# The sign-weight layers of the last stage, computed by pairs of groups with the units on the partitions in the first two layers

**Profiler page.** One profiled execution on the slowest core, in us unless ns is written; L12 is line 12 of the kernel. 1 busy time (PEld: TensorE's weight loads), 2 busy tenths in 40 slices (PEclk: granted clock), 3 DMA queues, 4 the chain that ended last, 5 costly groups with the idle time before them and its releaser, 6 DMA issues.

```text
span 2462.2 us, 92259 instructions
## 1 busy us (share of the span) xinstructions
PE 2311.8 (94%) x42096; PEld 1734.0 (70%) x42096; DVE 1529.6 (62%) x3088; ACT 815.6 (33%) x1703; POOL 169.2 (7%) x210
## 2 busy tenths in 40 slices
PE   5999999999699999799999999999999999999998
PEld 3666666666466666678878878787888787676766
DVE  5667666777556556466767676667667676433332
ACT  2344444443232232223332232333333322333333
POOL 1011110111112111000000000000000000000000
PEclk8999999999799999999999999999999999999999
DMA  4111211111243443131322232322313223222211
GB/s 142 31 47 52 79 33 50 51 50 55 85 137 127 154 143 109 39 104 63 104 87 88 87 101 74 99 68 86 105 62 104 87 87 100 74 83 70 79 52 53
DMA packets 103909, 203.30 MB, mean 83 GB/s; under 512 B 7393, under 2 KB 10977, under 8 KB 103265
## 3 DMA queue, kind: packets, MB, share of 16 engines
q1 hardware_dynamic: 103520, 197.39, 24.7%
HBM read 159.62 MB, written 37.75 MB: 80 GB/s over the span
## 4 chain that ended last, share of the span: by engine, by line
PE 78%; DVE 12%; issue 5%; ACT 3%; DMA 1%; SPq 0%; POOL 0%; DVEq 0%; ACTq 0%; POOLq 0%
PE ps L617 13%; PE ps L1708 13%; PE ps L391 9%; PE ps L1644 9%; PE ps L1005 8%; PE ps L304 4%; PE ps L1658 4%; PE ps L1018 4%; PE ps L405 2%; PE ps L336 2%; PE ps L1034 2%; PE ps L1059 2%; PE ps L1693 1%; PE ps L1988 1%; PE ps L320 1%
## 5 line engine op out<-in xcount | busy, mean ns | idle before, releaser
L1644 PE MATMUL ps<-qaT,wq 128*128 128x256 f32 x2560 | 335.4, 284 | 21.7 <-DVE qf L1815 10.7
L1644 PEld LDWEIGHTS ps<-qaT,wq 128*128 128x128 f32 x2560 | 312.4, 189 | 54.1 <-issue 23.1
L1708 PE MATMUL ps<-wvo,oT 128*128 128x512 f32 x1024 | 268.4, 402 | 1.1 <-ACT oT L1795 1.1
L391 PE MATMUL ps<-x,wm 32*32 32x508 f32 x7168 | 255.8, 598 | 2.7 <-issue 1.0
L1708 PEld LDWEIGHTS ps<-wvo,oT 128*128 128x128 f32 x1024 | 185.3, 190 | 43.8 <-issue 9.5
L1005 PE MATMUL ps<-wqkv_parts,yTs 128*128 128x512 f32 x768 | 200.7, 411 | 5.0 <-DVE v_ctxh L1170 4.5
L1815 DVE TENSOR_TENSOR qf<-ps,rope_turned 128x512 f32<-128x512 f32 x256 | 163.0, 678 | 44.2 <-PE ps L1644 44.2
L391 PEld LDWEIGHTS ps<-x,wm 32*32 32x32 f32 x7168 | 108.6, 103 | 102.9 <-issue 79.5
L1005 PEld LDWEIGHTS ps<-wqkv_parts,yTs 128*128 128x128 f32 x768 | 144.1, 194 | 47.8 <-issue 14.9
L1801 ACT ACTIVATE scores<-scores,rms 128x256 f32<-128x256 f32 x128 | 58.1, 501 | 319.3 <-DVE scores L1843 319.1
L617 PE MATMUL ps<-w_parts,yTs 128*128 128x138 f32 (+1 forms) x768 | 148.8, 347 | 4.0 <-DVE yTs L535 2.8
(11 more groups left out here) (231 smaller groups left out, 3639.2 us busy)
## 6 DMA issues: line engine op xcount, KB each, us to landing
wvo_low<-wvo_low SPq DMA_DIRECT2D x64, 1024.0 KB, 5.6
x_after<-xres SPq DMA_DIRECT2D x96, 256.0 KB
xin<-x_after SPq DMA_DIRECT2D x24, 1024.0 KB, 5.9
xres<-x_after SPq DMA_DIRECT2D x96, 256.0 KB
xin<-x SPq DMA_DIRECT2D x8, 1024.0 KB, 10.5
xres<-x SPq DMA_DIRECT2D x32, 256.0 KB
latent_stage<-w_o SPq DMA_DIRECT2D x8, 1024.0 KB, 5.5
out<-xres SPq DMA_DIRECT2D x32, 256.0 KB
```

The costliest lines, as they stand in the source:

```text
L391: mm = nc.tensor.matmul(k.pc[b * S:(b + 1) * S, g, EDGE:D - EDGE], k.wm[rows, b, near, :], k.x2[rows, b, at:at + IN], start=near == 0, sto ...
L1644: mm = nc.tensor.matmul(k.pb[:, 2 + kind, j * T2:(j + 1) * T2], lhsT, rhs, start=m == 0, stop=m == len(factors) - 1)
L1708: mm = nc.tensor.matmul(k.pb[:, g, :], l.oT[:, int(kind == 1), g, hp, :], l.wvl[:, hp, :] if kind == 2 else l.wvo[:, 4 * c + hp, :], start ...
```

**Timings so far.**

| what | value |
| --- | --- |
| time, median of 3 runs | 2462.79 us (2458.5 to 2466.09) |
| the profiled execution's own time | 2464.24 us |
| its span | 2462.2 us |
| PE busy, whole span | 2311.8 us (94%) |
| DVE busy, ACT busy | 1529.6 us (62%), 815.6 us (33%) |
| PE busy in each stretch of 50 us from 2150 to 2400 | 50.00 us |
| DVE, ACT busy in the stretch 2200 to 2250 | 19.01 us, 16.89 us |
| first dense matmul of the signs stage begins | 2112.20 us |
| wait of PE before the matmuls of the second and third layer, all groups | 6.1 us, ended by the copy into hT |
| eight dense matmuls of 512 columns, start to the start of what follows | 1.85 to 1.97 us |
| four transposes, start to the start of further transposes (2391.80 to 2392.23) | 0.43 us |
| VectorE's eviction of 128x640 in WA, twice a supergroup | 818 ns each |
| mean granted clock of TensorE | 0.983 |

**Reference program.**

```python
def conn_dense(kernel, x):
    w = jnp.where(kernel, jnp.asarray(1.0, x.dtype), jnp.asarray(-1.0, x.dtype))
    return x @ w

def ei_dense(x, kernel, scale, p):
    ne = round(x.shape[-1] * p)
    xx = jnp.concatenate([x[..., :ne], -p / (1.0 - p) * x[..., ne:]], axis=-1)
    return scale * conn_dense(kernel, xx)

def _L1_ffn_ref(x, k0, s0, k1, s1, k2, s2):      # p = 0.8
    h = jax.nn.relu(s0 * conn_dense(k0, x)) * 2.0
    h = jax.nn.relu(ei_dense(h, k1, s1, 0.8)) * 2.0
    return ei_dense(h, k2, s2, 0.8)

x = x + _L0_attn_ref(_L0_cond_ref(x, cond_512, ...), ...)
x = x + _L0_ffn_ref(_L0_cond2_ref(x, cond_512, ...), ...)
x = x + _L1_attn_ref(_L1_cond_ref(x, cond_512, ...), ...)
x = x + _L1_ffn_ref(_L1_cond2_ref(x, cond_512, ...), L1_ffn_k0, L1_ffn_s0, ...)
```

**Patch.** Two groups (256 tokens) go through the first two layers together. The weights' tile is now the stationary operand and the activations move, 256 columns at a time, so the output has 128 units on the partitions and two such unit blocks in each of two banks of pb. It is in the form that the next layer wants; relu goes to hid, ScalarE copies the high part into hT, and VectorE subtracts for the low part, all by bank. B2 and B4 are gone. B1 is done at even steps, B3 at odd ones, and B5 as before for each group, two steps behind, with the slots of the convolution at "1" and "2".

```diff
@@ -112,7 +112,7 @@
-    SIGNS: ("B3", "B4", "B5"),
+    SIGNS: ("B5", "L5"),
 }
 def parts(name, lo, hi):
...
 
-LAST = {"L2": "B2", "LE": "BE", "L3": "B3", "LM": "VM"}
+LAST = {"L2": "B2", "LE": "BE", "L3": "B3", "LM": "VM", "L5": "B5"}
 
...
 EXPERTS_PE = ("1", "B2", "B1", "3", "B3", "WL", "2", "BB")
-SIGNS_PE = ("1", "B3", "B1", "B4", "2", "B5", "B2")
+EVEN_SIGNS = ("1", "B1", "B5", "2")
+ODD_SIGNS = ("1", "B3", "B5", "2")
...
              fill(ODD_LATENT, (), ("CT",)) + NEXT_LATENT),
-    SIGNS: (fill(SIGNS_PE, ("C1",), ("WA", "EA")), fill(SIGNS_PE, ("WB", "EB"), ("CT", "EC")),
-            fill(SIGNS_PE, ("Y.0",), ("Y.1",)), fill(SIGNS_PE, ("Y.2",), ("CT",))),
+    SIGNS: (fill(EVEN_SIGNS, ("C1",), ("WA", "EA")), fill(ODD_SIGNS, ("WB", "EB"), ("CT", "EC")),
+            fill(EVEN_SIGNS, ("Y.0",), ("Y.1",)), fill(ODD_SIGNS, ("Y.2",), ("CT",)), ("B5", "L5")),
 }
...
              fill(EVEN_LATENT_ACT, (), ("Y",)), fill(ODD_LATENT_ACT)),
-    SIGNS: (("C1", "B3", "B4", "B1", "B2"), ("WB", "B3", "B4", "B1", "CT", "CU", "B2"),
-            ("B3", "B4", "B1", "B2"), ("Y", "B3", "B4", "B1", "CT", "CU", "B2")),
+    SIGNS: (("C1", "B1"), ("WB", "B3", "CT", "CU"), ("B1",), ("Y", "B3", "CT", "CU"), ()),
 }
 EVEN_ATTN_DVE = ("B1q", "B2", "B1k", "1", "BE", "2", "B3.0", "B3.1", "B1v", "B1w", "3", "WE")
...
-    SIGNS: (("C1", "B4", "WA", "EA", "B5", "B2"), ("EB", "B4", "CT", "EC", "CU", "B5", "B2"),
-            ("B4", "B5", "B2"), ("Y", "B4", "CT", "CU", "B5", "B2")),
+    SIGNS: (("C1", "B1", "B5", "WA", "EA"), ("EB", "B5", "B3", "CT", "EC", "CU"), ("B1", "B5"),
+            ("Y", "B5", "B3", "CT", "CU"), ("B5", "L5")),
 }
 POOL_ORDER = {
     ATTN: (("XE", "B3"), ("C1", "WV", "B3"), ("B3",), ("B3",), ("XE", "B3", "L3")),
     EXPERTS: (("B3", "XE"), ("B3", "C1", "WV"), ("B3",), ("B3",)),
     LATENT: (("XE",), ("C1", "WV"), (), ()),
-    SIGNS: (("XE",), ("C1", "WV"), (), ()),
+    SIGNS: (("XE",), ("C1", "WV"), (), (), ()),
 }
 
...
         kind = "conv" if name in CONV_SLOTS else "late" if name in LATE[phase] else "main"
-        lag = 0 if kind != "late" else 1 if phase != ATTN or name in LAST else 2
-        if kind in want and t >= lag:
+        lag = 0 if kind != "late" else 2 if phase in (ATTN, SIGNS) and name not in LAST else 1
+        if kind in want and t - lag >= phase * GROUPS:
             out.append((LAST.get(name, name), int(part) if part else None, phase, t - lag))
 
     if t == 0:
@@ -228,7 +228,7 @@
             add(main, entry, ("conv", "late", "main"))
     else:
         between = []
-        for entry in order[late][4 if late == ATTN else k]:
+        for entry in order[late][4 if late in (ATTN, SIGNS) else k]:
             if entry[0] == "+":
                 between.append(entry[1:])
...
         act.wait_ge(k.y_turned, n + 1)
-        act.wait_ge(k.b1_done, max(n - 1, 0))
+        if n >= 3 * GROUPS + 2:
+            act.wait_ge(k.units_done, 4 * ((n - 3 * GROUPS) // 2) - 2)
+        else:
+            act.wait_ge(k.b1_done, max(n - 1, 0))
         nc.scalar.copy(k.yTs[:, 0, g, :, :].rearrange("p c t -> p (c t)"), k.pc[:, 2 + g, :]
                        ).then_inc(k.yT_high, 1)
...
     s.w = sb("wsign", [P, 3, 1, KC, D], F32R)
-    s.hid = sb("hid", [P, D])
-    s.hT = sb("hT", [P, 2, KC, P], F32R)
+    s.hid = sb("hid", [P, KC, T2])
+
+    sb = Region(nc, k, k.base, 32768, 49152)
+    s.hT = [sb(f"hT_{layer}", [P, 2, KC, T2], F32R) for layer in range(2)]
 
     s.raw = Region(nc, k, k.base, WORK - 10240, WORK)("raw", [P, 3, KC, D // 4], mybir.dt.int32)
...
 
+def hidden_layer(nc, k, s, layer, xT, low):
+
+    for bank in range(2):
+        for xpart in range(2):
+            if xpart == 1 and bank == 0:
+                low()
+            for j in range(2):
+                units = slice((2 * bank + j) * P, (2 * bank + j + 1) * P)
+                for c in range(KC):
+                    mm = nc.tensor.matmul(k.pb[:, bank, j * T2:(j + 1) * T2],
+                                          s.w[:, layer, 0, c, units], xT(xpart, c),
+                                          start=xpart + j + c == 0, stop=xpart == 1 and c == KC - 1,
+                                          skip_group_check=True)
+        mm.then_inc(k.units_done, 1)
+    return mm
+
+
 def signs_tensor(pe, nc, k, s, slot, n):
     g = n - 3 * GROUPS
+    p = g // 2
     if slot == "B1":
         if g == 0:
             pe.wait_ge(k.w_ready, 2 + KC)
             pe.wait_ge(k.out_ready, n)
-        pe.wait_ge(k.yT_high, n + 1)
-        pe.wait_ge(k.hid_ready, 2 * g - 1 if g else 0)
-        dense_split(nc, k.pb[:, 0, :], k.yTs[:, :, n % 2, :, :], s.w[:, 0, :, :, :], SIGNED,
-                    lambda: pe.wait_ge(k.yT_low, n + 1)).then_inc(k.b1_done, 1)
-    if slot in ("B2", "B4"):
-        layer = 0 if slot == "B2" else 1
-        pe.wait_ge(k.hid_ready, 2 * g + layer + 1)
-        pe.wait_ge(k.hT_low, 2 * g + layer)
-        for c in range(KC):
-            mm = nc.tensor.transpose(k.pb[:, 3, c * P:(c + 1) * P], s.hid[:, c * P:(c + 1) * P],
-                                     k.ident[:, :])
-        mm.then_inc(k.hid_turned, 1)
-    if slot in ("B3", "B5"):
-        layer = 1 if slot == "B3" else 2
-        pe.wait_ge(k.hT_high, 2 * g + layer)
-        if slot == "B3":
-            pe.wait_ge(k.hid_ready, 2 * g)
-            if g == 0:
-                pe.wait_ge(k.w_ready, NW)
-        if slot == "B5":
-            pe.wait_ge(k.out_ready, n)
-        dense_split(nc, k.pb[:, layer, :], s.hT, s.w[:, layer, :, :, :], SIGNED,
-                    lambda: pe.wait_ge(k.hT_low, 2 * g + layer)
-                    ).then_inc(k.dense2_done if slot == "B3" else k.dense3_done, 1)
+        pe.wait_ge(k.yT_high, n + 2)
+        pe.wait_ge(k.hid_ready, 4 * p)
+        hidden_layer(nc, k, s, 0, lambda xpart, c: k.yTs[:, xpart, :, c, :],
+                     lambda: pe.wait_ge(k.yT_low, n + 2))
+    if slot == "B3":
+        if p == 0:
+            pe.wait_ge(k.w_ready, NW)
+        pe.wait_ge(k.hid_ready, 4 * p + 2)
+        pe.wait_ge(k.hT_high, 4 * p + 2)
+        hidden_layer(nc, k, s, 1, lambda xpart, c: s.hT[0][:, xpart, c, :],
+                     lambda: pe.wait_ge(k.hT_low, 4 * p + 2))
+    if slot == "B5":
+
+        pe.wait_ge(k.hT_low, 4 * p + 4)
+        if g >= 2:
+            pe.wait_ge(k.out_ready, n - 1)
+        tokens = slice(g % 2 * P, (g % 2 + 1) * P)
+        dense_split(nc, k.pb[:, 2 + g % 2, :], s.hT[1][:, :, :, tokens], s.w[:, 2, :, :, :], SIGNED
+                    ).then_inc(k.dense3_done, 1)
 
 
 def signs_scalar(act, nc, k, s, slot, n):
+    p = (n - 3 * GROUPS) // 2
+    layer = 0 if slot == "B1" else 1
+    at = 4 * p + 2 * layer
+    act.wait_ge(k.hT_low, at)
+    for bank in range(2):
+        act.wait_ge(k.units_done, at + bank + 1)
+        nc.scalar.activation(s.hid[:, 2 * bank:2 * bank + 2, :].rearrange("p c t -> p (c t)"),
+                             k.pb[:, bank, :], ACT.Relu, scale=s.scales[:, layer:layer + 1]
+                             ).then_inc(k.hid_ready, 1)
+        if bank == 0:
+
+            if layer == 0:
+                act.wait_ge(k.units_done, 4 * p)
+            else:
+                act.wait_ge(k.dense3_done, 2 * p)
+        act.wait_ge(k.hid_ready, at + bank + 1)
+        nc.scalar.copy(s.hT[layer][:, 0, 2 * bank:2 * bank + 2, :], s.hid[:, 2 * bank:2 * bank + 2, :]
+                       ).then_inc(k.hT_high, 1)
+
+
+def signs_vector(dve, nc, k, s, slot, n):
     g = n - 3 * GROUPS
-    if slot in ("B2", "B4"):
-        layer = 0 if slot == "B2" else 1
-        act.wait_ge(k.hid_turned, 2 * g + layer + 1)
-        act.wait_ge(k.dense3_done if slot == "B2" else k.dense2_done, g + layer)
-        nc.scalar.copy(s.hT[:, 0, :, :].rearrange("p c t -> p (c t)"), k.pb[:, 3, :]
-                       ).then_inc(k.hT_high, 1)
     if slot in ("B1", "B3"):
         layer = 0 if slot == "B1" else 1
-        if slot == "B1":
-            act.wait_ge(k.b1_done, n + 1)
-        else:
-            act.wait_ge(k.dense2_done, g + 1)
-        act.wait_ge(k.hid_turned, 2 * g + layer)
-        nc.scalar.activation(s.hid[:, :], k.pb[:, layer, :], ACT.Relu,
-                             scale=s.scales[:, layer:layer + 1]).then_inc(k.hid_ready, 1)
-
-
-def signs_vector(dve, nc, k, s, slot, n):
-    g = n - 3 * GROUPS
-    if slot in ("B2", "B4"):
-        layer = 0 if slot == "B2" else 1
-        dve.wait_ge(k.hT_high, 2 * g + layer + 1)
-        nc.vector.tensor_tensor(s.hT[:, 1, :, :].rearrange("p c t -> p (c t)"), k.pb[:, 3, :],
-                                s.hT[:, 0, :, :].rearrange("p c t -> p (c t)").bitcast(F32),
-                                ALU.subtract).then_inc(k.hT_low, 1)
+        for bank in range(2):
+            some = slice(2 * bank, 2 * bank + 2)
+            dve.wait_ge(k.hT_high, 4 * (g // 2) + 2 * layer + bank + 1)
+            nc.vector.tensor_tensor(s.hT[layer][:, 1, some, :], s.hid[:, some, :],
```

(8 more changed lines are left out.)

**After the run.** New time over old: 1.0208, so slower.

The changed kernel takes 2514.21 us (median of 4 runs, 2508.16 to 2519.82) against 2462.78 us before: the ratio is 1.0208, with a 95% interval of 1.019 to 1.0226, so 51 us slower.

The account below looks back on a forecast made before the run. TensorE was taken to bound the last stage: 39 us saved and 61 us of added waits gave 2485 us, and two or three clock falls 2492. It predicted 2491 us, range 2470 to 2528.

Parts of the forecast that it names:

- 64 turns between the layers go: Last stage, TensorE: two transposed turns per group between the layers are removed, 0.53 or 0.43 us per four transposes, about 31 us saved.
- waits for the turned units go: Last stage, TensorE: the 6.1 us of waits for the turned units go, and some 2 us at the end.
- halved matmuls: Dense layers on TensorE: 256-column matmuls take 0.12 us each, half of a 512-column one's 0.23 to 0.24, so cost nothing.
- C1 and Y.0 wait for VectorE's last subtraction, 13 times: Last stage, TensorE: next C1 or Y.0 waits 3.1 us for that subtraction, 13 times, 41 us added.
- WB waits behind EA: Last stage, TensorE: WB follows EA at once, waits for two evictions and a small step, 1.9 us, 7 times, 13 us.
- waits in the last groups: End of the last stage: the last groups, without convolution, wait about 7 us.
- falls of the clock: TensorE after waits: one fall costs some 3 us; two or three of the 13 waits bringing one gives 2492 us.
- The removal: Last stage, TensorE: turns and their waits go while halved matmuls cost nothing, together 39 us less.
- The chain that the forecast named: After the previous pair's third layer: copy, relu, copy, CT and CU, VectorE's last subtraction; about 4.1 us with EC every other case.
- The strongest way to the other side: ScalarE's SBUF copies much shorter, or waits overlap: C1, Y.0 and WB stand under 1 us, 2444 us; faster given 0.08.
- the forecast's other terms alone: Last stage without clock falls: 39 us less and 61 us more, 22 us slower, 2485 us.
- The forecast's own case of falls at all 13 waits: TensorE in the last stage: if all 13 waits before C1 and Y.0 bring a clock fall, about 2525 us.

**Why the prediction was right about the waits and short on the clock.**

The forecast was 2491 us, slower; 2514 was measured, inside the range of 2470 to 2528. The main cause of the loss is the order of the work: the change put convolution steps that depend on each other side by side on TensorE, and put ScalarE's work on the turned groups behind the hidden layer's copies. TensorE stood still for 8 us of the last stage before; now it stands for 57, and the clock falls because it stands: about 28 us more in the profiled execution, some 32 at the median. With the paired layers kept, the third layer put back between the convolution's steps, and the turned groups taken first on ScalarE and VectorE, the kernel takes 2435.47 us, 25 us less than before.

The steps that wait are three kinds of convolution matmuls and one dense layer. C1 and Y.0 wait for VectorE's last subtraction on the turned groups, WB for VectorE's work behind EA, and B1, the first dense layer, in the last groups for the turned groups' copies.

Point by point, in the profiled execution, from the first dense matmul of the stage to the end (350.0 us before, 394.8 after):

| term | forecast | measured |
| --- | --- | --- |
| 64 turns between the layers go | -31 us | about -32 us, as the remainder: without waits and slow clock the stage is 341.8 us before (350.0 - 8.2) and 310.2 after (394.8 - 57.0 - 27.6) |
| waits for the turned units go | -8 us | -8.2 us (6.1 before the second and third layers, 1.6 before the turns, 0.5 before the first WB) |
| halved matmuls | 0 | 0: 65.4 us for 512 of 256 columns, 64.9 for 256 of 512 |
| C1 and Y.0 wait for VectorE's last subtraction, 13 times | +41 us | +38.6 us (18.5 + 20.1) |
| WB waits behind EA | +13 us (7 times 1.9) | +11.6 us (6 times 1.93; the first WB did not wait) |
| waits in the last groups | +7 us | +6.8 us (4.1 + 2.7) |
| falls of the clock | +7 us (two or three of 13 waits) | +27.6 us (17 falls) |

- The removal was right. The transposes and the waits between the layers went, and matmuls of 256 columns that each load their weights cost TensorE no more than half of one of 512.
- The waits were right to within 4 us in 61. The chain that the forecast named is the one in the trace: third layer done, ScalarE's copy, relu and copy, the two turned groups, VectorE's last subtraction, each starting as the one before it ends. The forecast copies from SBUF at 0.60 us; they took 0.62, against 0.59 for the old ones from PSUM. The Trainium skill, VectorE: DVE Perf Modes, in its section on the TRN2 errata, gives ScalarE a larger fixed cost from SBUF than from PSUM; the trace agrees, by 0.03 us.
- The strongest way to the other side, that these copies are much shorter or the waits overlap, did not occur.
- The step that failed is the term of the clock. The forecast let two or three of the 13 waits of 3 us bring the clock down. It fell after twelve of the 13 (one C1 ran at 3.40 us behind its wait, the others took 4.66 to 5.95, and every Y.0 3.6 to 3.75 instead of 2.33), after three of the six shorter waits of WB (3.26 instead of 1.85), and in both last waits for B1 (5.56 and 5.59 instead of 4.06). By group: Y 9.6 us, C1 10.2, WB 4.3, B1 3.0, small ones 0.5. With matmuls placed in the same standing time, whose result is never read, none of these steps was slow and the kernel took 2482.59 us, which is close to what the forecast's other terms alone had given: 2485. The forecast's own case of falls at all 13 waits, 2525, was near the truth for the count but too dear for one: a fall cost 1.3 to 2.5 us here, 1.6 in the mean, not 3. The Trainium skill, TensorE: Matmul & The Clock Gate, in the section on what is actually happening, says that the throttled clock is the default and that activity releases it; the run with matmuls in the waits agrees: C1 took 3.40 us in all six places, against up to 5.95 in the changed kernel.
- With ScalarE and VectorE alone reordered, so that the turned groups come first, the 13 waits shrink from 3 us to 1.5 or 1.65 and the kernel takes 2475.12 us. I had expected 2504: the waits were put at 2.0 us, and it was not foreseen that the clock would stay up at all thirteen, which is 20 us.

What stays open: why the clock fell after the 1.93 us before WB in three places of six in the changed kernel and in all six of the one with ScalarE reordered, but never after 1.5 or 1.65 us before Y.0 and C1; and why it stayed up after a few of the longer waits, as after the last one of the changed kernel, 2.67 us, behind which it fell in the three other kernels. No run varied the length of a wait or what TensorE did around it by itself.

**What to carry to other kernels.**

When work is taken off the engine that bounds a kernel, look at what that work was hiding: between two dependent steps of another chain, even 2 us of dense matmuls are cover, and a new order must keep such blocks between them. Take the chain on the other engines from the last release to the first use and compare it with what the bounding engine has to do meanwhile; that sum was good to 4 us in 61 here. Then price the standing time twice, once as a wait and once for the matmuls behind it at half clock.

**What the runs showed of the hardware that was not expected.**

- Waits of 2 to 3 us in a TensorE that is otherwise always busy brought its clock down in most places. In the changed kernel it fell behind waits of 2.42 to 3.09 us before C1 and Y.0 in 12 of 13 places, behind 2.05 us before B1 in 2 of 2, behind 1.93 us before WB in 3 of 6, and not behind the last one of 2.67 us. In the kernel with ScalarE and VectorE reordered it fell behind 1.93 us in 6 of 6 places, behind 2.67 and 2.70 us in 2 of 3, and behind 1.50 and 1.65 us in none of 13.
- Useless matmuls put into the standing time made the kernel 32 us faster (2514.21 to 2482.59), with the same waits between the engines.
- The clock also follows the spread of one kernel's runs: the four runs of the change took 2508, 2512, 2516 and 2520 us at mean clocks of 0.969, 0.967, 0.965 and 0.963.
